# Contexts of an attention block moved by transfers instead of turned on TensorE, with the sums inverted once and widened through memory

### Which function is being tuned?

```python
# x: (16, 512, 256); 16 heads of 16 features
q, k, v = split_heads(x @ Wq + bq), split_heads(x @ Wk + bk), split_heads(x @ Wv + bv)
bias = alibi_slopes(H)[:, None, None] * rel          # pos[None,:] - pos[None,:].T
scores = einsum('bhqd,bhkd->bhqk', q, k) * scale + bias[None]
ctx = einsum('bhqk,bhkd->bhqd', softmax(scores), v)
x = layernorm(x + ctx.reshape(B, S, E) @ Wo + bo)
probs = softmax(x @ Wr.T)
h = gelu(x @ W1[7] + b1[7])
y = (h @ W2[7] + b2[7]) * probs[:, 7:8]
x = layernorm(x + y)
```

### What was edited?

The fills `ct` and `cb` go, with what VectorE and ScalarE did for them. Each group of contexts is kept in one of two slots of `ctx_t`, each with a semaphore of its own, and moved from there by four transfers of 16 rows to `ctx_rows`, where features lie on the partitions, and by a fifth of the four rows of sums to `sums`. VectorE inverts the 128x64 tile of sums once a sequence; the queue writes the inverses to memory, waits, and reads them back with each head's row broadcast over 16 partitions (`inv_wide`). GpSimd multiplies the contexts by them; ScalarE and GpSimd make the high and low parts. Values are filled at steps 7 and 15 (3 and 11 before), the last projection at 63 (59 before). A function that could fill projections and values in two parts is there, but with `PART = 0` both parts are issued at one step. Declarations of semaphores and of the new memory tensor are left out below.

```diff
@@ -41,9 +41,12 @@
 STEPS = 64
 MAX_FROM = 20
-USES = ((3, "v", 0), (7, "ct", 0), (11, "v", 1), (15, "ct", 1), (19, "wo", 0), (23, "nm", 1), (27, "wo", 1), (31, "ct", 2),
-        (35, "proj", 0), (39, "ct", 3), (43, "proj", 1), (47, "cb", 0), (51, "proj", 2), (55, "nm", 0), (59, "proj", 3), (63, "cb", 1),
+USES = ((7, "v", 0), (15, "v", 1), (19, "wo", 0), (23, "nm", 1), (27, "wo", 1),
+        (35, "proj", 0), (43, "proj", 1), (51, "proj", 2), (55, "nm", 0), (63, "proj", 3),
         (3, "wr", 0), (35, "yt", 0), (43, "yt", 1))
+IN_PARTS = ("proj", "v")
+PART = 0
 HIGH_AT = {15: 0, 23: 1}
 LOW_AT = {17: 0, 25: 1}
@@ -51,23 +54,27 @@
 STATS_AT = {33: 0, 49: 1}
 MOMENTS_AT = {41: 0, 57: 1}
 NORM_AT = {1: 0, 9: 1}
-KEPT = 6
+INVERT_AT = 13
+CTX_HIGH_AT = {37: 0, 45: 1}
+KEPT = 2
+MOVES = 5 * 16
+SUMS = 64
 SECOND_AT = {31: (0, 0), 35: (0, 1), 39: (1, 0), 43: (1, 1), 47: (2, 0), 51: (2, 1), 55: (3, 0), 59: (3, 1)}
 PRESENT = {"proj": (0, 13), "v": (0, 14), ("nm", 0): (-1, 14), ("nm", 1): (0, 15),
-           "ct": (1, 16), "cb": (1, 16), "wo": (2, 17), "wr": (15, 15), "yt": (15, 15)}
+           "wo": (2, 17), "wr": (15, 15), "yt": (15, 15)}
 FIRST, LAST = -1, BATCH - 1
 PRODUCTS_AT = {47: 0, 51: 1, 55: 2, 59: 3}
-ASIDE = {(-1, 3): ("wo", 0, BATCH), (-1, 4): ("wo", 1, BATCH), (-1, 5): ("ct", 0, BATCH), (-1, 6): ("ct", 1, BATCH),
-         (-1, 7): ("ct", 2, BATCH), (0, 0): ("ct", 3, BATCH), (0, 1): ("cb", 0, BATCH), (0, 2): ("cb", 1, BATCH),
-         (0, 4): ("wo", 0, BATCH + 1), (0, 5): ("wo", 1, BATCH + 1)}
-READ_BEHIND = {(-1, 3): (-1, -1), (-1, 4): (-1, 2), (-1, 5): (-1, 3), (-1, 6): (-1, 5)}
+ASIDE = {(-1, 3): ("wo", 0, BATCH), (-1, 4): ("wo", 1, BATCH), (0, 4): ("wo", 0, BATCH + 1), (0, 5): ("wo", 1, BATCH + 1)}
+READ_BEHIND = {(-1, 3): (-1, -1), (-1, 4): (-1, 2)}
 SPLIT_WEIGHTS_AT = {26: 0, 28: 1, 37: 2, 41: 3}
 SECOND_BEHIND = ((2,), (), (3,), (4,), (), (5,), (), (6, 7))
 EPILOGUE_BEHIND = (3, 5, 7)
...
@@ -157,8 +164,10 @@
         m_parts = [sb(f"m_parts{f}", [8, 2, SEQ], F32R) for f in range(CH)]
         probs = sb("probs", [P, 8, SEQ])
         ctx_t = sb("ctx_t", [P, KEPT, SEQ])
-        inv = sb("inv", [P, TILES, HEADS])
-        ctx_tok = sb("ctx_tok", [P, TILES, DIM])
+        ctx_rows = sb("ctx_rows", [P, 2, CH, SEQ])
+        sums = sb("sums", [P, SUMS])
+        inv_wide = sb("inv_wide", [P, CH, SEQ])
         ct_hi = sb("ct_hi", [P, CH, SEQ], F32R)
         ct_lo = sb("ct_lo", [P, CH, SEQ], F32R)
         x_res = sb("x_res", [P, TILES, DIM])
...
@@ -308,8 +322,8 @@
         w2_view = io["L0_ffn_W2"][last_expert].rearrange("(c p) n -> p c n", p=P)
         weights = [io[f"L0_attn_W{n}"].rearrange("(c p) n -> p c n", p=P) for n in "qkvo"]
-        w_raw = [ctx_t[:, i, :].rearrange("p (c n) -> p c n", c=CH) for i in range(4)]
-        bv_cols = ctx_tok[:, 0, :].rearrange("p (c m) -> p c m", c=CH)
+        w_raw = [ctx_rows[:, i // 2, i % 2, :].rearrange("p (c n) -> p c n", c=CH) for i in range(4)]
+        bv_cols = inv_wide[:, 0, 0:DIM].rearrange("p (c m) -> p c m", c=CH)
         ps_second = [ps_side, ps_exp[0], ps_exp[1], ps_pv]
@@ -428,7 +442,32 @@
                 sync.wait_ge(ln_done, w * 2 + 2)
                 sync.dma_start(y_view[w], normed[:]).then_inc(y_saved, 16)
+            def move(b, g):
+                sync.wait_ge(ctx_kept, b * GROUPS + g + 1)
+                wait(sync, ct_low, b - 1)
+                for j in range(4):
+                    row = (4 * g + j) * HEAD_DIM % P
+                    sync.dma_start(ctx_rows[row:row + HEAD_DIM, b % 2, g // 2, :],
+                                   ctx_t[32 * j:32 * j + HEAD_DIM, g % KEPT, :]).then_inc(ctx_moved[g % KEPT], 16)
+                sync.dma_start(sums[32 * g:32 * g + 32, :],
+                               ctx_t[HEAD_DIM:P:32, g % KEPT, :].rearrange("j (a n) -> j a n", n=SUMS)).then_inc(ctx_moved[g % KEPT], 16)
+            def widen(b):
+                wait(sync, inv_landed, b * 32)
+                sync.wait_ge(inv_done, b + 1)
+                sync.dma_start(inv_dram.rearrange("h (a n) -> (h a) n", n=SUMS), sums[:]).then_inc(inv_saved, 16)
+                wait(sync, ctx_scaled, b)
+                sync.wait_ge(inv_saved, b * 16 + 16)
+                for c in range(CH):
+                    sync.dma_start(inv_wide[:, c, :], inv_dram[8 * c:8 * c + 8].rearrange("h (a n) -> h a n", a=1).to_broadcast([8, HEAD_DIM, SEQ])
+                                   ).then_inc(inv_landed, 16)
             def slot(s, e):
+                if has_w(s):
+                    move(s - 1, GROUPS - 1)
                 if within(s, 0, BATCH - 2):
                     wait(sync, exp_full, s * STEPS)
@@ -449,7 +488,10 @@
                     sync.dma_start(y_res[1][:], y_view[1]).then_inc(y_res_in[1], 16)
                 if has_o(s - 1):
                     keep(s - 3)
+                if has_w(s):
+                    widen(s - 1)
                 if has_e(s):
+                    move(s, 0)
                     maxima(s, e, 1)
                 if has_a(s):
                     sync.wait_ge(xt_low, s * 2 + 6)
@@ -460,9 +502,14 @@
                     if has_o(s):
                         sync.wait_ge(side_read, used(s, "wo", 1))
                     sync.dma_start(x_res[:], x_view[s - 1]).then_inc(xres_in, 16)
+                if has_e(s):
+                    move(s, 1)
                 if has_a(s):
                     save(s + 2, 0, 0)
                     save(s + 2, 0, 1)
+                if has_e(s):
+                    move(s, 2)
+                if has_a(s):
                     save(s + 2, 1, 0)
                 if within(s, -1, BATCH - 2):
                     maxima(s, 1 - e, 0)
@@ -506,9 +553,11 @@
             sync.wait_ge(side_full, used(BATCH - 1, "yt", 1))
             sync.dma_start(y_turn[0][:], y_view[2]).then_inc(y_turn_in[0], 16)
+            move(BATCH - 1, GROUPS - 1)
+            keep(BATCH - 3)
+            widen(BATCH - 1)
             sync.wait_ge(side_read, used(BATCH, "wo", 1))
             sync.dma_start(x_res[:], x_view[BATCH - 1]).then_inc(xres_in, 16)
-            keep(BATCH - 3)
             def f_store(w):
                 sync.wait_ge(f_ln_done, count(w + 1))
@@ -589,28 +638,30 @@
                 if c == CH - 1:
                     last.then_inc(second_full, 1)
+            def fill_part(kind, i, s, part):
+                if part == 0:
+                    wait(pe, side_read, used(s, kind, i) - 1)
+                if kind == "proj":
+                    if part == 0:
+                        pe.wait_ge(xt_low, s * 2 + 6)
+                    k, f = i % 2, i // 2
+                    at = slice(f * P, (f + 1) * P)
+                    nc.tensor.matmul(ps_side[:], w_hi[:, k, part, at], xt_hi[:, part], start=part == 0, stop=False)
+                    nc.tensor.matmul(ps_side[:], w_hi[:, k, part, at], xt_lo[:, part], start=False, stop=False)
+                    last = nc.tensor.matmul(ps_side[:], w_lo[:, k, part, at], xt_hi[:, part], start=False, stop=part == CH - 1)
+                if kind == "v":
+                    t = slice((2 * i + part) * P, (2 * i + part + 1) * P)
+                    last = three_products(ps_side[:, part * DIM:(part + 1) * DIM], [
+                        (xt_hi[:, c, t], xt_lo[:, c, t], w_hi[:, 2, c], w_lo[:, 2, c]) for c in range(CH)])
+                if part == 1:
+                    last.then_inc(side_full, 1)
             def fill(kind, i, s):
                 wait(pe, side_read, used(s, kind, i) - 1)
                 if s == FIRST:
                     pe.wait_ge(second_read, 1)
-                if kind == "proj":
-                    pe.wait_ge(xt_low, s * 2 + 6)
-                    k, f = i % 2, i // 2
-                    last = three_products(ps_side[:], [
-                        (w_hi[:, k, c, f * P:(f + 1) * P], w_lo[:, k, c, f * P:(f + 1) * P], xt_hi[:, c], xt_lo[:, c])
-                        for c in range(CH)])
-                if kind == "v":
-                    for h in range(2):
-                        t = slice((2 * i + h) * P, (2 * i + h + 1) * P)
-                        last = three_products(ps_side[:, h * DIM:(h + 1) * DIM], [
-                            (xt_hi[:, c, t], xt_lo[:, c, t], w_hi[:, 2, c], w_lo[:, 2, c]) for c in range(CH)])
-                if kind == "ct":
-                    if i == 0:
-                        pe.wait_ge(ctx_kept, s * GROUPS)
-                    for g in range(GROUPS):
-                        last = nc.tensor.transpose(ps_side[:, g * P:(g + 1) * P], ctx_t[:, ((s - 1) * GROUPS + g) % KEPT, i * P:(i + 1) * P], ident[:])
                 if kind == "wr":
                     pe.wait_ge(f_const_in, 16 * 2)
                     for c in range(CH):
@@ -621,10 +672,8 @@
                         pe.wait_ge(y_turn_in[0], 16)
                     for t in range(TILES):
                         last = nc.tensor.transpose(ps_side[:, t * P:(t + 1) * P], y_turn[0][:, t, i * P:(i + 1) * P], ident[:])
-                if kind == "cb":
```

(78 more changed lines are left out.)

### Where does the old version spend its time?

The page is one execution under the profiler, slowest core; times in us unless marked ns, Lnnn a source line. Parts: engine busy times, 40 slices in busy tenths (PEclk is TensorE's granted clock), DMA queues, the critical chain, the costliest instruction groups (busy, mean ns, idle before and its releaser), DMA issues.

```text
span 1378.1 us, 23443 instructions
## 1 busy us (share of the span) xinstructions
PE 1333.7 (97%) x8455; PEld 812.6 (59%) x8455; DVE 1073.9 (78%) x1683; ACT 831.9 (60%) x1491; POOL 164.7 (12%) x151
## 2 busy tenths in 40 slices
PE   4899999999999999999999999999999999999997
PEld 3434444454444444444444444344889999999997
DVE  5777888888889888988888888883766665665665
ACT  2277777777777777777777777677333333333431
POOL 0000000001000010010000100001332222222221
PEclk8699999999999999999999999999999999999999
DMA  6847365474563846728457265520122121121120
GB/s 190 148 113 123 94 136 110 111 140 105 142 123 110 144 95 134 154 79 155 105 127 139 90 135 114 130 86 25 62 68 86 46 76 61 46 91 46 46 91 31
DMA packets 101909, 141.48 MB, mean 103 GB/s; under 512 B 11529, under 2 KB 55961, under 8 KB 101785
## 3 DMA queue, kind: packets, MB, share of 16 engines
q1 hardware_dynamic: 101824, 140.37, 43.9%
HBM read 88.95 MB, written 50.46 MB: 101 GB/s over the span
## 4 chain that ended last, share of the span: by engine, by line
PE 91%; DVE 3%; ACT 2%; DMA 1%; SPq 1%; issue 1%; POOL 0%; POOLq 0%; DVEq 0%; ACTq 0%
PE ps_exp L542 19%; PE ps_pv L552 18%; PE ps_max L727 13%; PE ps_max L745 13%; PE ps_max L571 8%; PE ps_side L528 6%; PE ps_side L530 4%; PE ps_side L529 4%; PE ps_side L613 3%; PE ps_side L626 1%; ACT probs L790 1%; PE ps_side L636 1%; PE ps_pv L707 1%; DVE mx L933 1%; PE ps_exp L692 1%; DMA xt<-in_inputs_turned 1%
## 5 line engine op out<-in xcount | busy, mean ns | idle before, releaser
L790 ACT ACTIVATE probs<-ps_exp 128x512 f32<-128x512 f32 x1024 | 562.2, 596 | 187.1 <-PE ps_exp L542 185.0
L933 DVE TENSOR_REDUCE mx<-ps_max 128x2 f32<-128x1024 f32 x512 | 615.6, 1216 | 58.2 <-PE ps_max L571 57.4
L542 PE MATMUL ps_exp<-qs,ks 52*128 52x512 f32 x1024 | 405.8, 463 | 11.1 <-ACT probs L790 8.5
L571 PE MATMUL ps_max<-ks,qs 50*128 50x512 f32 x1024 | 372.4, 458 | 12.9 <-DVE mx L933 7.6
L542 PEld LDWEIGHTS ps_exp<-qs,ks 52*128 52x128 f32 x1024 | 164.8, 184 | 309.3 <-ACT probs L790 269.2
L552 PE MATMUL ps_pv<-probs,vals 128*32 128x512 f32 x2048 | 273.1, 605 | 0.3 <-ACT probs L790 0.3
L898 ACT ACTIVATE act_out<-ps_max,b 128x512 f32<-128x512 f32 x128 | 87.9, 690 | 175.2 <-PE ps_max L727 174.8
L745 PE MATMUL ps_max<-w,h_hi 128*128 128x256 f32 x1024 | 191.5, 286 | 0.1
L727 PE MATMUL ps_max<-xt_hi,w 128*128 128x512 f32 x512 | 182.1, 401 | 2.5 <-DVE xt_lo L1116 1.5
L745 PEld LDWEIGHTS ps_max<-w,h_hi 128*128 128x128 f32 x1024 | 161.2, 190 | 4.0 <-DVE ffn L1073 0.3
L571 PEld LDWEIGHTS ps_max<-ks,qs 50*128 50x128 f32 x1024 | 148.1, 189 | 22.2 <-DVE mx L933 14.2
(11 more groups left out here) (142 smaller groups left out, 1527.3 us busy)
## 6 DMA issues: line engine op xcount, KB each, us to landing
qs<-q_parts_dram SPq DMA_DIRECT2D x186, 128.0 KB, 5.7
ks<-k_parts_dram SPq DMA_DIRECT2D x186, 128.0 KB, 6.6
q_parts_dram<-q_parts SPq DMA_DIRECT2D x64, 256.0 KB, 2.0
k_parts_dram<-k_parts SPq DMA_DIRECT2D x64, 256.0 KB, 5.4
rows_to_turn<-attn_out SPq DMA_DIRECT2D x18, 512.0 KB, 4.6
xt<-in_inputs_turned SPq DMA_DIRECT2D x16, 512.0 KB, 3.8
x_res<-in_L_attn_inputs SPq DMA_DIRECT2D x16, 512.0 KB, 4.3
attn_out<-normed SPq DMA_DIRECT2D x16, 512.0 KB, 7.4
```

Source lines behind the costliest of these rows:

```text
L542: nc.tensor.matmul(ps_exp[u % 2][:], ks[e][low:low + ROWS_EXP, c, kt * P:(kt + 1) * P], qs[e][low:low + ROWS_EXP, c, :], start=True, stop= ...
L571: last = nc.tensor.matmul(ps_max[n % 2][:, odd, :], qs[e][low:low + ROWS_MAX, c, qt * P:(qt + 1) * P], ks[e][low:low + ROWS_MAX, c, :], st ...
L790: nc.scalar.activation(probs[:, u % 8, :], ps_exp[u % 2][:], ACT.Exp).then_inc(exp_done, 1)
L933: nc.vector.tensor_reduce(mx[:, c // 4, qt, :].rearrange("p (o c) -> p o c", o=2)[:, :, c % 4:c % 4 + 1], ps_max[n % 2][:], AX_X, ALU.max) ...
```

### How fast was the old version?

| | us |
|---|---|
| median of 3 runs | 1378.97 |
| profiled execution, own time | 1379.85 |
| its span | 1378.1 |
| TensorE busy (matmul) | 1333.7 (97%) |
| TensorE weight load busy | 812.6 (59%) |
| VectorE busy | 1073.9 (78%) |
| ScalarE busy | 831.9 (60%) |
| GpSimd busy | 164.7 (12%) |
| one row maximum on VectorE (512 of them) | 1.216 |
| one exponential on ScalarE (1024 of them) | 0.596 |
| one slot, from one `wo` fill (703.14) to the same in the next slot (759.55) | 56.4 |

### What was expected?

TensorE, busy every microsecond at clock 1.00, was taken to pace each 56.4 us slot. A 3.5 us stall against 2 won, over 14 slots, gave plus 21, plus 4 for worse waits, less 3.6: 1400 us, range 1350 to 1428.

### What happened to the run time?

Run time went up by 3.1%.

The changed kernel takes 1425.97 us (median of 4), the kernel before 1378.7 us beside it: ratio 1.0312, 95% interval 1.0248 to 1.0377. One of its four executions (1450.21 us) ran in a slower state of the chip and is left out of the ratio; the other three average 1422.7 us, 43 more than before. The profiled execution took 1416.01 us.

A forecast was written before the change was run, and what follows sets the result against it.

The forecast's parts named there:

- TensorE is busy in every microsecond, so removed fills are time won, 2 us a slot.: In each 56.4 us slot: six fills of 0.59 to 0.60 us leave TensorE's chain, winning about 2 us a slot.
- The maxima come late because the round trip stands ahead of them in the queue.: In the transfer queue: maxima land about 31 us into a slot, wanted at 27, a stall near 3.5 us.
- The write lands behind the 512 KB store.: In the transfer queue: the small write lands behind a store that took 8.0 us, 23 us into the slot.
- Four microseconds for one or two worse waits.: Across the slots: one or two worse waits than the ordinary stall add 4 us to the whole time.
- The moved value and projection fills cost nothing of their own.: In the slots: the last projection's read falling where no fill stands only limits the win to 2 us; no separate cost.
- The round trip holds up the maxima alone.: In the transfer queue: only the row maxima were counted as delayed, a stall near 3.5 us a slot.
- The feed-forward part wins 3.6 us.: In the tail, the feed-forward part: its asides go, winning 3.6 us once.

### Why the prediction had the sign right and the size wrong

Forecast were 1400 us, 21 more than before; measured were 1426, 47 more (43 by the ratio). The cause of the slowdown is this: what was taken off TensorE was worth nothing, and what was put in its place came late. With the contexts' turning fills simply left out of the kernel before, the time did not move (ratio 1.0002, 0.9966 to 1.0038). With the row maxima issued ahead of the round trip of the inverses (their write to memory, the wait for it, the broadcasts back), and the scaled contexts read later, the changed kernel fell from 1.0312 to 1.0103 of before; with the values and the last projection back at their old steps as well it came to 1.0006. So about 29 us (0.0209 of 1380) are late arrivals with the clock that they cost, about 13 (0.0097) the moved fill steps, and within 0.3% nothing is left over.

That the sign came out right was in part luck. The forecast was 28 us won by fills in 14 slots, 49 lost by ordinary waits for the maxima, 4 by worse ones, 3.6 won behind: 21 more. The profiled execution has 0 won by fills, 5.5 lost in the slots with ordinary waits, 21.5 in three slots with worse ones, 10.6 by the moved fill steps, 0.3 at the start and 1.9 won behind: 36 more. Two large terms were wrong in opposite directions, and the loss came from terms put at 4 and at nothing.

1. *TensorE is busy in every microsecond, so removed fills are time won, 2 us a slot.* This is the step that failed. Six fills of 0.6 us went and four steps took 3.09 us without a fill as they took 3.10 with one. Two score products are in flight; each must wait for the exponential that frees its bank, and the wait of weight loads for exponentials grew from 269 to 322 us in the kernel with the fills gone and the rest on time, which took as long as the kernel before (1.0006). The 53 us are the fills' own 54 (six of 0.6 us in 15 slots). The profile before had a sign of it: weight loads waited 269 us for exponentials although TensorE showed 97% busy, with ends of matmuls that are modelled. I took 2.5 us as the length of four steps without a fill by subtracting the fill; the fill had stood in a gap. There was a difference of 0.17 us to be seen: four steps with a long fill are 3.92 us less 1.58, or 2.34, with a short one 3.10 less 0.59, or 2.51, and a true sum would give the same twice. By these numbers I estimate TensorE's own work at 2.34 us and the gap at 0.76, of which the short fill left 0.17 open.

2. *The maxima come late because the round trip stands ahead of them in the queue.* Right as a mechanism, far too large as the ordinary case. In the slot that I read the inverse write was back 21 us in (23 forecast), the maxima landed at 29 (31), and their reader, step 32, wanted them at 27 (27). The ordinary wait was 1.0 to 2.4 us instead of 3.5, and the slots 2 to 13 lost only 5.5 us together, where 3.5 in each would be 42. Delaying the maxima alone in the kernel before cost 5.2%, which shows how little slack they have.

3. *The write lands behind the 512 KB store.* Wrong. With the store moved behind the maxima the write still took 6.3 us (4.8 to 10.4 over the slots); issued 10 us after the last large transfer it took 1.5. What is left for it to wait behind are the 1.5 MB of part loads issued just before it; taking them away was not tried. The Trainium skill, "DMA: Bandwidth & Descriptors", section "Queues, rings and completion order", says that each transfer engine takes its descriptors in ring order and that a completion is signalled only after that engine's earlier writes; the 7.0 us against 1.5 for the same 32 KB agree.

4. *Four microseconds for one or two worse waits.* Mis-sized, and the second step that failed. Slot 1 lost 6.5 us (wait of 5.8), slot 14, where 2 MB of weights go ahead of the write, 8.4 (wait of 9.0), and slot 15 6.6 (wait of 2.7): 21.5 us. With the transfers of those weights moved behind the maxima slot 14's half came down from 36.0 to 26.6 us, below the 27.7 before. The forecast had no term for the clock: behind the wait in slot 15 the granted clock was 0.50 from 965 to 975 us. The Trainium skill, "TensorE: Matmul & The Clock Gate", Part 1, has the engine fall to 1.2 GHz when it idles; the granted clock of 0.50 behind these waits agrees. How long the write took tells the long slots from the others: in two variants of the changed kernel (the store, or the feed-forward weights, sent behind the maxima) every slot up to 13 with a write of 7.3 us or more took 32.5 us or more from step 23 to 55, and every one with 6.4 or less took 28.8 or less.

5. *The moved value and projection fills cost nothing of their own.* I had noticed that the last projection's read and the normalisations fall into steps without a fill, and counted it only as a smaller win. It was a loss, on ScalarE, where three exponentials then follow each other late: 0.80 us a slot (28.88 for 28.08 from step 55 to 23), 13.4 us measured by putting the steps back.

6. *The round trip holds up the maxima alone.* It has a second deadline. Issuing the maxima first left the kernel at 1423 us: the inverses now came late for ScalarE's copy at step 37, which stands between exponentials. With both put right it came to 1393 us; the copies moved alone were not run.

7. *The feed-forward part wins 3.6 us.* It won 1.9 us between the two profiled executions.

What stays open: the total cost of the clock was not measured by itself. In the kernel with only the maxima ahead ScalarE's waits for the scaled contexts (17.5 us) do not add up to the loss of about 30 us that ended when the copies were moved as well. Part of the rest is the clock: in slot 12 a stop of TensorE of 1.54 us was followed by ten microseconds at a granted clock of 0.66, and that half slot took 32.4 us for 28.3. Four slots with waits of 0.65 to 0.68 us lost 0.7 us or 2.3, and why they differ is not shown.

### What carries over to other kernels?

Before counting removed work as time won, compare stretches with and without it: if a long fill and a short fill give different remainders, the short one may stand in a gap, and an engine shown as fully busy may be paced by another; leaving the work out of the old kernel settles it in one run. A small write with a wait for it, put into a shared queue, costs what the queue still has in front of it (5 to 10 us here), not its own 1.5 us, and holds up everything behind it: list every consumer with the step at which it needs its data, and put the round trip behind the ones with least slack. When fills are moved, look at the in-order engine that reads them, not only at the one that makes them.

### What did the hardware show that I had not expected?

Short waits cost more than their length. A wait of 2.97 us for the maxima, with a granted clock of 0.73 in its window and 0.93 in the next, cost 4.4 us; a stop of 1.54 us was followed by 0.66 for ten microseconds, with only the maxima ahead; a wait of 2.7 us in slot 15 of the changed kernel by clocks of 0.50 for ten microseconds, although TensorE showed busy for 5.00 and 4.32 of each five:

```profile
965.00:970.00 5.00, 5.00 (x20) 1.77 (x16) 1.60 (x2) 3.57 (x7) 2.36 (x1) 0.50 0.08 18
970.00:975.00 5.00, 4.32 (x16) 1.05 (x12) 2.68 (x4) 2.17 (x4) 0.00 (x0) 0.50 0.05 13
```

(Changed kernel, windows as above.) And the long slots are not the same in each execution: with the transfers of the feed-forward weights moved, five slots whose program had not changed took 33 to 36 us from step 23 to 55 where the changed kernel's profile has 28.3 to 31.1, and in just these and slot 1, long in both, the small write took 7.6 to 9.8 us.
